# First steps of a fused AdaLN, decay-attention and expert block: zero multiplications on TensorE, another order of loads, and the experts' gate row made apart

## The diff under test

On TensorE, 12 multiplications of a tile of zeros stand first and 5 more behind the wait for silu(c); the turn of group 0 goes ahead of the modulation columns. The row product of step 0 is cut from 512 to 256 columns (ga alone), and that of sb moves behind the gates of step 0. The loads of both queues have another order: the decay input goes behind the first third of wmod, the last half of wmod is issued behind the normalised rows of group 0, and x of group 1 waits for the value weight. The third weight's high and low parts, and the statistics of groups 1 and 2, come later on ScalarE and VectorE. The experts' gate row gb goes to DRAM and back by transfers of its own, later, under a semaphore of its own, and VectorE makes it at the end of step 1.

```diff
--- before.py
+++ after.py
@@ -248,6 +248,7 @@
         s_modout = sem("mod_rows_out")
         s_ga = sem("ga_broadcast_in")
         s_mb = sem("mod_broadcast_in")
+        s_gb = sem("gb_broadcast_in")
         s_w1 = sem("w1_in")
         s_w2 = sem("w2_in")
         s_b2 = sem("b2_in")
@@ -388,16 +389,17 @@
 
             load_x(0, 0)
             load_attn_w(1)
+            load_attn_w(0)
+            sp.wait_ge(s_attnw[1], 16)
             load_x(1, 1)
-            load_attn_w(0)
-            load_x(2, 0)
             load_attn_w(2)
             for dst, src in ((gcol, ln_gamma), (bcol, ln_beta), (rw, router_w), (rb, router_b.partition_broadcast(P)),
                              (b1c, b1)):
                 sp.dma_start(dst[:], src).then_inc(s_small, 16)
-            load_attn_w(3)
-            for g in range(3, XFIRST):
+            for g in range(2, XFIRST):
                 load_x(g, g % 2)
+                if g == 2:
+                    load_attn_w(3)
 
             mod_rows = mod_dram.rearrange("b (j d) -> b j d", j=4)
             sp.wait_ge(s_modrow, 1)
@@ -406,12 +408,10 @@
             sp.dma_start(MB[:, :, 0, :], mod_rows[:, 0, :].partition_broadcast(P)).then_inc(s_ga, 16)
             for g in range(XFIRST, XFIRST + 2):
                 load_x(g, g % 2)
-            sp.wait_ge(s_modrow, 2)
             sp.wait_ge(s_modr2, 2)
-            sp.dma_start(mod_rows[:, 1:4, :], modr[:, 1:4, :]).then_inc(s_modout, 16)
+            sp.dma_start(mod_rows[:, 1:3, :], modr[:, 1:3, :]).then_inc(s_modout, 16)
             sp.wait_ge(s_modout, 32)
             sp.dma_start(MB[:, :, 1:3, :], mod_rows[:, 1:3, :].partition_broadcast(P)).then_inc(s_mb, 16)
-            sp.dma_start(GB[:], mod_rows[:, 3, :].partition_broadcast(P)).then_inc(s_mb, 16)
 
             def store_x1(g):
 
@@ -431,8 +431,12 @@
             store_x1(0)
             for g in range(XFIRST + 2, GROUPS):
                 load_x(g, g % 2)
+            sp.wait_ge(s_modrow, 2)
+            sp.dma_start(mod_rows[:, 3, :], modr[:, 3, :]).then_inc(s_modout, 16)
+            sp.wait_ge(s_modout, 48)
+            sp.dma_start(GB[:], mod_rows[:, 3, :].partition_broadcast(P)).then_inc(s_gb, 16)
             store_x1(1)
-            sp.wait_ge(s_mb, 32)
+            sp.wait_ge(s_gb, 16)
             for g in range(GROUPS):
                 store_rows(g)
                 if has(g + 2):
@@ -576,7 +580,7 @@
 
                 q = g % 2
                 if g == 0:
-                    pool.wait_ge(s_mb, 16 * 2)
+                    pool.wait_ge(s_mb, 16)
                 pool.wait_ge(s_xn2, TG * g + TG)
                 for t in range(TG):
                     pool.tensor_tensor(xn2[q][:, t, :], xn2[q][:, t, :], MB[:, g // GPB, 2, :], ALU.mult)\
@@ -686,11 +690,10 @@
         @block.scalar
         def _(act):
             wmod_k = wmod.rearrange("(k p) n -> p k n", p=P)
-            act.dma_start(lamraw[:], beta_ch).then_inc(s_beta, 16)
             act.dma_start(ct[:], cT).then_inc(s_beta, 16)
             act.dma_start(wm[:, :, 0:2 * D], wmod_k[:, :, 0:2 * D]).then_inc(s_mod_in, 16)
-            act.dma_start(wm[:, :, 2 * D:4 * D], wmod_k[:, :, 2 * D:4 * D]).then_inc(s_modga_in, 16)
-            act.dma_start(wm[:, :, 4 * D:], wmod_k[:, :, 4 * D:]).then_inc(s_modrest_in, 16)
+            act.dma_start(lamraw[:], beta_ch).then_inc(s_beta, 16)
+            act.dma_start(wm[:, :, 2 * D:3 * D], wmod_k[:, :, 2 * D:3 * D]).then_inc(s_modga_in, 16)
             act.wait_ge(s_beta, 32)
             act.activation(lam[:], lamraw[:], ACT.Sigmoid).then_inc(s_lam, 1)
             act.activation(sct[:], ct[:], ACT.Silu).then_inc(s_sct, 1)
@@ -787,10 +790,11 @@
 
             attn_w_hi(1)
             x_normed(0)
+            act.dma_start(wm[:, :, 3 * D:], wmod_k[:, :, 3 * D:]).then_inc(s_modrest_in, 16)
             attn_w_hi(0)
-            attn_w_hi(2)
             h_rows(0)
             h_hi(0)
+            attn_w_hi(2)
             for s in range(GROUPS):
                 if has(s - 4):
                     h2_turned(s - 4)
@@ -815,10 +819,10 @@
                 if s < GROUPS - 1:
                     gate_of(s)
                 if s == 0:
-                    act.wait_ge(s_modrow, 1)
+                    act.wait_ge(s_modps, 2)
                     act.activation(modr[:, 1, :], psum[0:B, BO, D:2 * D], ACT.Identity).then_inc(s_modr2, 1)
                 if s == 1:
-                    act.wait_ge(s_modps, 2)
+                    act.wait_ge(s_modps, 3)
                     act.activation(modr[:, 2, :], psum[0:B, BH, 0:D], ACT.Identity, bias=1.0).then_inc(s_modr2, 1)
 
             h2_turned(GROUPS - 4)
@@ -1040,11 +1044,20 @@
                     pe.matmul(psum[:, b, :], whi[:, 0, 0, 0:P], whi[:, 0].rearrange("p k d -> p (k d)"), start=True,
                               stop=True)
 
-            mod_columns()
+            def spin_zeros(n):
+
+                for _ in range(n):
+                    pe.matmul(psum[:, BN, 0:P], zeros[:, 0:P], zeros[:, 0:P], start=True, stop=True)
+
+            pe.wait_ge(s_zeros, 1)
+            spin_zeros(12)
+            pe.wait_ge(s_sct, 1)
+            spin_zeros(5)
             pe.wait_ge(s_pc, 4)
             turn_xn(0)
+            mod_columns()
             pe.wait_ge(s_modga_in, 16)
-            mod_rows(BO, 2, 2).then_inc(s_modps, 1)
+            mod_rows(BO, 2, 1).then_inc(s_modps, 1)
             for s in range(GROUPS):
                 if s == 0:
                     pe.wait_ge(s_wlo, 1)
@@ -1067,6 +1080,8 @@
                     turn_h2(s - 3)
                 if s == 0:
                     pe.wait_ge(s_modrest_in, 16)
+                    pe.wait_ge(s_modrow, 1)
+                    mod_rows(BO, 3, 1, D).then_inc(s_modps, 1)
                     mod_rows(BH, 4, 1)
                 if s == 1:
                     mod_rows(BH, 5, 1, D).then_inc(s_modps, 1)
@@ -1454,7 +1469,7 @@
 
                 q, b = g % 2, g // GPB
                 v.wait_ge(s_mv["h"], TG * (g + 1))
-                v.wait_ge(s_mb, 16 * 2)
+                v.wait_ge(s_mb, 16)
                 v.wait_ge(s_h2, TG * (g - 1))
                 for t in range(TG):
                     v.scalar_tensor_tensor(out=xn2[q][:, t, :], in0=x1[q][:, t, :], scalar=mv[q][:, KIND["h"], t, 0:1],
@@ -1483,20 +1498,22 @@
                 v.tensor_tensor(W2lo[0][:, half, :], W2raw[:, half, :], f32(W2hi[0][:, half, :]), ALU.subtract)\
                     .then_inc(s_w2lo, WP // 2)
 
-            for g in range(2):
-                x_stats(g)
-                means("x", g)
+            x_stats(0)
+            means("x", 0)
             attn_w_lo(0, 1)
             attn_w_lo(1, 0)
+            x_stats(1)
+            means("x", 1)
             mod_columns()
-            attn_w_lo(2, 2)
-            x_stats(2)
-            means("x", 2)
             h_lo(0)
             attention_gate_row()
             for s in range(GROUPS - 1):
                 states(s)
                 y_product(s)
+                if s == 0:
+                    attn_w_lo(2, 2)
+                    x_stats(2)
+                    means("x", 2)
                 if has(s - 1):
                     gated(s - 1)
                 if has(s - 4):
@@ -1507,8 +1524,6 @@
                 means("y", s)
                 if has(s + 1):
                     h_lo(s + 1)
-                if s == 1:
-                    second_gate_row()
                 if s == GROUPS - 4:
                     best(GATE_PARTS[0], 0)
                 if s == GROUPS - 3:
@@ -1525,6 +1540,8 @@
                     means("x", s + 3)
                 if has(s - 1):
                     means("h", s - 1)
+                if s == 1:
+                    second_gate_row()
 
             states(GROUPS - 1)
             y_product(GROUPS - 1)
```

## What the kernel has to compute

```python
mod = (_silu(L0_c) @ L0_wmod).reshape(L0_c.shape[0], 6, 1, -1)
sa, ca, ga, sb, cb, gb = (mod[:, 0], mod[:, 1], mod[:, 2], mod[:, 3], mod[:, 4], mod[:, 5])
ga = (2 * (ga >= 0) - 1) * jnp.maximum(jnp.abs(ga), 0.25)
gb = (2 * (gb >= 0) - 1) * jnp.maximum(jnp.abs(gb), 0.25)
h = _layernorm(x, axis=-1) * (1 + ca) + sa
x = x + ga * _L0_attn_ref(h, ...)   # q, v, silu gate; y = q * scan(v, sigmoid(beta)); LN(y) * gate @ Wo.T
h = _layernorm(x, axis=-1) * (1 + cb) + sb
x = x + gb * _L0_ffn_ref(h, ...)    # top 2 of 8 experts, capacity 1.2, gelu
```

## The kernel as it stood

| | us |
|---|---|
| median of 3 runs | 610.62 |
| lowest, highest | 609.55, 613.65 |
| the profiled execution's own time | 611.16 |
| its span in the trace | 609.4 |
| PE (TensorE) busy | 571.7 (94%) |
| DVE (VectorE) busy | 455.9 (75%) |
| ACT (ScalarE) busy | 270.9 (44%) |
| POOL (GpSimd) busy | 337.9 (55%) |

### One profiled run, no edit

The page is one execution under the profiler, slowest core; times in us unless marked ns, Lnnn a source line. Parts: engine busy times, 40 slices in busy tenths (PEclk is TensorE's granted clock), DMA queues, the critical chain, the costliest instruction groups (busy, mean ns, idle before and its releaser), DMA issues.

```text
span 609.4 us, 11867 instructions
## 1 busy us (share of the span) xinstructions
PE 571.7 (94%) x4187; PEld 540.3 (89%) x4187; DVE 455.9 (75%) x1084; ACT 270.9 (44%) x486; POOL 337.9 (55%) x358
## 2 busy tenths in 40 slices
PE   4989999999876999999999999999999999999993
PEld 2778889999675899899999989989989989998993
DVE  2798888898878887786777687877669765786643
ACT  4666767775344554352343261444244433244200
POOL 5358887778544625545535757455666553342333
PEclk9999999999975999999999999999999999999998
DMA  7247652243323826634734755654574662342223
GB/s 261 88 158 214 212 197 76 100 158 103 117 42 78 291 66 151 155 60 84 194 81 80 205 115 96 179 125 79 110 212 79 158 144 42 74 72 27 27 29 36
DMA packets 55027, 72.78 MB, mean 119 GB/s; under 512 B 9128, under 2 KB 45868, under 8 KB 54832
## 3 DMA queue, kind: packets, MB, share of 16 engines
q0 software_dynamic: 17488, 31.16, 26.9%
q1 hardware_dynamic: 36368, 39.16, 20.0%
q10 hardware_dynamic: 1104, 1.58, 0.7%
HBM read 47.84 MB, written 24.04 MB: 118 GB/s over the span
## 4 chain that ended last, share of the span: by engine, by line
PE 63%; DVE 10%; issue 2%; POOL 1%; ACT 1%; DVEq 0%; ACTq 0%; POOLq 0%
PE psum L343 20%; PE psum L345 19%; PE psum L344 19%; PE psum L1137 3%; DVE glo L1721 2%; DVE W1lo L1704 1%; DVE ghi L1719 1%; PE psum L1124 1%; DVE ohlo L1601 1%; PE psum L941 1%; PE psum L1000 1%; DVE yu L1689 1%; ACT hThi L866 0%; DVE W1lo L1477 0%; DVE csum L1579 0%
## 5 line engine op out<-in xcount | busy, mean ns | idle before, releaser
L664 POOL DMA_INDIRECT out<-yb,sidx x77 | 122.2, 1587 | 173.3 <-DVE yb L1693 140.5
L875 ACT ACTIVATE g<-psum,b1c 128x512 f32<-128x512 f32 (+2 forms) x168 | 102.0, 612 | 127.5 <-PE psum L345 124.1
L343 PE MATMUL psum<-W2hi,ghi 128*128 128x256 f32 (+1 forms) x536 | 151.8, 283 | 0.7 <-DVE yu L1689 0.7
L345 PE MATMUL psum<-W2hi,glo 128*128 128x256 f32 (+1 forms) x536 | 151.5, 283 | 0.0
L344 PE MATMUL psum<-W2lo,ghi 128*128 128x256 f32 (+1 forms) x536 | 151.2, 282 | 0.0
L343 PE MATMUL psum<-hThi,W1hi 128*128 128x384 f32 (+3 forms) x344 | 120.2, 349 | 1.6 <-DVE hTlo L1658 1.4
L344 PE MATMUL psum<-hTlo,W1hi 128*128 128x384 f32 (+3 forms) x344 | 117.7, 342 | 0.0
L345 PE MATMUL psum<-hThi,W1lo 128*128 128x384 f32 (+3 forms) x344 | 117.7, 342 | 0.0
L649 POOL DMA_INDIRECT xg<-token_rows,gidx x80 | 91.6, 1145 | 34.7 <-issue 34.0
L1721 DVE TENSOR_TENSOR glo<-g,ghi 128x512 fp32r<-128x512 f32 (+2 forms) x168 | 100.8, 600 | 5.8
L343 PEld LDWEIGHTS psum<-W2hi,ghi 128*128 128x128 f32 (+1 forms) x536 | 101.1, 189 | 1.5 <-DVE yu L1689 1.3
(11 more groups left out here) (195 smaller groups left out, 973.9 us busy)
## 6 DMA issues: line engine op xcount, KB each, us to landing
W1raw<-w SPq DMA_DIRECT2D x8, 1024.0 KB, 6.1
W2raw<-w SPq DMA_DIRECT2D x8, 1024.0 KB, 5.7
X<-x SPq DMA_DIRECT2D x16, 256.0 KB, 3.3
out<-x SPq DMA_DIRECT2D x16, 256.0 KB, 2.3
token_rows<-GB SPq DMA_DIRECT2D x16, 256.0 KB, 3.2
token_rows<-h SPq DMA_DIRECT2D x16, 256.0 KB, 2.6
wm<-wmod ACTq DMA_DIRECT2D x3, 512.0 KB, 9.0
out<-zeros SPq DMA_DIRECT2D x1, 1280.0 KB, 5.4
```

The costliest lines, as they stand in the source:

```text
L343: eng.matmul(dst, lh, rh, start=(i == 0), stop=False)
L345: mm = eng.matmul(dst, ll, rh, start=False, stop=(i == n - 1))
L664: pool.indirect_dma_start(out=out, out_offset=bass.IndirectOffsetOnAxis(ap=sidx[:, e, t:t + 1].bitcast(U32), axis=0), in_=yb[:, t, :], in_ ...
L875: act.activation(g32[m % NG][:, 0:n], psum[:, m % 4, 0:n], ACT.Gelu_apprx_tanh, bias=b1c[:, e, m:m + 1]).then_inc(s_gelu, 1)
```

## Timing with the edit

The kernel now needs 1.1% more time.

| | before | changed |
|---|---|---|
| median of 13 runs, us | 610.58 | 617.74 |
| lowest, highest | 609.55, 613.84 | 615.20, 622.69 |
| span of the profiled execution | 609.4 | 616.8 |
| mean granted clock of that execution | 0.978 | 0.964 |

The ratio is 1.0112, with a 95% interval of 1.0089 to 1.0136: the changed kernel is slower by about 1.1%, and these two sets of runs do not overlap. The kernel before was run again beside the experiments: its median was 613.61 us (609.43 to 616.03, 31 runs) beside the first four of them and 611.71 us (609.84 to 615.33, 19 runs) beside the last two. The ratio of an experiment is that of the means, against those runs and not against 610.58 us.

What follows compares the result with a forecast made beforehand. TensorE is nearly always busy once step 0 runs, so savings before its first projection bound the gain. Projection 1.3 us earlier, perhaps 0.5 from the broadcast, less VectorE work: 1 to 2.5 us saved, 609.0 us, range 606.0 to 611.8.

Steps and rivals of the forecast that it cites:

- late decay input: Before step 0: queued behind the 512 KB load, it delays sigmoid and silu; normalised rows near 10.3 us, not 8.15.
- warm once, warm for good: TensorE before step 0: zeros from the start warm it; columns take about 1.8 us, not 3.54, transposes 0.5.
- the gate row made apart: Ahead of the first projection: frees some 2.5 us of TensorE and brings the row's broadcast forward.
- the earlier broadcast: Gate row's broadcast, brought forward by making the row apart: worth perhaps 0.5 us later on.
- same work in step 1: Second gate row in step 1: its work stays the same; no cost of its own given.
- VectorE work moved into step 0: Third weight's low part and group 2 statistics: 1.7 us of VectorE moved from idle time, given back.
- The prediction's own way to a slower kernel: Late decay input and VectorE work in step 0 outweigh the warm clock: 612 us; slower by over 1% had chance 0.02.
- nothing change behind the first steps: Everything after the first steps: no change in time.

## Afterwards

### Why the prediction was wrong

The prediction was 609.0 us, within 606.0 to 611.8, with the change a little faster. The kernel took 617.74 us, against 610.58 before, a ratio of 1.0112.

**The main cause.** TensorE ran the first 24 projection matmuls, those of step 0, at half rate. They were 0.21 us apart and not 0.11, at a granted clock of 0.50 (1.2 GHz), and from the first start to the last they took 5.04 us and not 2.69: 2.35 us lost. The clock had fallen in an idle gap of 2.0 us that the change opened in front of them. In the kernel before, TensorE was busy without a gap from 9.01 us on, and its last work ahead of the projections, a row product of 512 columns, ended at 16.85 us, 0.17 us before the first of them. It took 3.41 us, where a warm engine took 1.88, and yet the projections behind it ran at full rate: this work had warmed the engine just in time. The change halved it and sped it up, to 1.03 us, and nothing took its place. When more zeros filled the idle stretches (24 and not 12 in front, 9 behind the row product), with nothing else touched, the granted clock was 1.00 up to 38 us and the projections were 0.12 us apart. The scans with which VectorE begins its work of a step began 3.6 us earlier in step 1, 1.3 us of it because the projections began earlier, at 15.40 us. The prediction had the late decay input in its sum and put that start at 15.7 us, so what its sum lacked up to there is the half rate. This kernel took 613.25 us and not 617.74, and its ratio, to runs of the kernel before beside it, was 1.0019 and not 1.0112: 4.5 us by the medians, 5.7 us by the ratios. By step 4 its scans were 3.4 us ahead of the changed kernel's; the rest lies behind the attention steps, which is taken up below.

**The step that failed: warm once, warm for good.** The prediction said that zeros from the start would warm the engine and that the columns would then take 1.8 us. It did not ask what TensorE does between being warm and being needed. The zeros ended at 6.1 us and the engine stood idle until 8.6 us. The five zeros issued then, mostly at a clock of 0.50, took 2.36 us and held the transposes back until 10.73 us, though the normalised rows were ready at 10.03. The transposes took 1.06 us and not 0.5, and the columns 2.14. With the gaps filled these took 0.63 and 1.85 us. The h rows began at 14.12 us and not near 13.1, and the first projection at 16.67 us and not 15.7. The Trainium skill says in TensorE: Matmul & The Clock Gate, Part 1, that "the default state is throttled, and activity releases the throttle"; by that rule, each idle stretch puts the gain at risk, and here a clock of 0.50 came in or right behind each of the three.

**Neither leaving the zeros out nor adding them alone helps.** Without them, all else as changed, the projections were again 0.21 us apart, now on an engine that had not become warm before them, and the kernel took 616.89 us, a ratio of 1.0071. With the zeros alone in the old kernel, the warm engine finished its row product at 13.0 us and not at 16.9, stood idle for 4 us, and had its clock at 0.50 for the projections. In that profiled execution step 4's scans began 2.4 us later than in the kernel before; the ratio over ten runs was 1.0014, not separable from 1.

**The term that was read with the wrong sign: the gate row made apart.** The prediction counted 2.5 us of TensorE freed ahead of the first projection as a gain. That work was not on the path: the projections waited for the split h rows, which came at 16.88 us, as the product ended at 16.85. It cost nothing and kept the engine busy. Nor did the earlier broadcast bring the 0.5 us forecast for it: it was issued at 19.6 us and not 20.0, and GpSimd, which had waited 1.0 us for it, no longer did, but began its work with it at 27.9 us and not 26.2, behind other work that came later. The row product's other half, moved behind the gates of step 0, now is on the path: the row products there take 1.89 us and not 1.03, 0.86 us more, and the prediction had no term for it.

**The step that was passed over: where in the step the second gate row stands.** The prediction's "same work in step 1" was true, and it was the place that counted. Before, its 1.8 us on VectorE filled the wait for the output products, which the residual (x plus the attention's output) needs. Now VectorE waits 1.03 us for those, and does the row later, straight before the scans of step 2. From scans to scans step 1 became 1.1 us longer, TensorE's gap in step 2 grew from 1.6 to 2.7 us, the clock fell to 0.50 behind it, and step 2 became 1.2 us longer; step 3 then gave 0.7 us back. With the row put back alone, steps 1, 2 and 3 took 10.24, 8.33 and 9.21 us, as in the kernel before, and no stretch at 0.50 stood in step 2. That kernel took 616.88 us, a ratio of 1.0064 (1.0033 to 1.0094), which the runs alone hardly tell from 1.0112 (1.0089 to 1.0136). Why step 3 is shorter behind a long step 2, no run says.

**What was right.** The late decay input did move the normalised rows: they were ready at 10.03 us, against 10.3 forecast and 8.15 before. Loaded first again, with all else as changed, it let the first projection begin at 13.96 us, 2.7 us earlier, and the later projections alone were at half rate (4.01 us from first start to last). That kernel took 615.24 us, a ratio of 1.0021 (0.9982 to 1.0061), about as low as with the gaps filled. So the late input ate 2.7 of the 3.1 us by which the other changes brought the start forward. It explains why nothing was there to pay for the losses; the losses against the kernel before lie elsewhere, since even with the late input the first projection came 0.35 us earlier than there. Early decay input and filled gaps together were not tried. VectorE work moved into step 0 cost little: with both repairs (the gaps filled with zeros, the second gate row at its old place), step 0 took 1.13 us more than before, of which 0.86 us are the row product. The prediction's own way to a slower kernel, 612 us by the late input and this VectorE work, was thus not the one that came.

**The account up to step 4.** First projection -0.35 us, projections at half rate +2.35, the rest of step 0 up to its row products +0.28, row products +0.86, gate row in step 1 +1.11, lower clock in step 2 +1.24, step 3 -0.70. The sum is +4.79 us, which is the delay of step 4's scans, and 3.59 us of it are TensorE at half rate. With both repairs the kernel took 611.54 us, a ratio of 1.0001 (0.9973 to 1.0028).

**Behind the attention steps, and what stays open.** The prediction had nothing change behind the first steps, but in the two profiled executions 3 us more were lost between the last scans and the routing's prefix sums: 27.0 us before, 30.0 after. No instruction there was changed. In the eight profiled executions the time of this stretch follows its mean granted clock: 26.2 us at 1.00 (with the second gate row put back, and with both repairs), 26.5 at 0.94 (gaps filled), 27.0 at 0.89 (the kernel before), 30.0 at 0.82 (the changed kernel) and at 0.81 (decay input first), 30.3 at 0.77 (zeros alone) and 31.2 at 0.73 (no zeros). So TensorE at half rate goes with these 3 us too. Why the clock is lower there for longer in some executions stays open: runs of one kernel differ in it, as the kernel before has runs near 610 us with a mean granted clock of 0.982 to 0.984 and runs near 614 us with 0.972 to 0.977. Whether the changed start makes the longer form likelier was not tried.

### What to carry to other kernels

Before taking work away from in front of a hot loop on TensorE, look at what the engine does in the last microseconds before the loop: off-path work that ends just as the operands arrive can be what warms the engine, and shortening it can turn into an idle gap and a loop at half rate. The zeros here brought the whole loop to full rate only when they reached up to its first matmul. And small work on another engine is placed by the wait that it can fill, not by the step in which it stands: 1.8 us of it cost nothing in one slot and over 1 us, with a clock drop behind it, in another.

### What the runs showed of the hardware

Idle gaps of 2.0, 2.5 and 2.7 us in the changed kernel each had a granted clock of 0.50 in them or right behind, while gaps of 1.6 us in step 2 of four kernels were not. The length of a gap does not settle it alone. In the routing of the kernel with both repairs, the clock stayed at 1.00 behind a gap of 2.16 us at 172.3 us, and fell at 182.6 us, behind another of 3.19 us. In the kernel before, the clock fell at 170.2 us, with no gap above 0.5 us in the 10 us ahead. And with the decay input loaded first it fell 1.3 us after TensorE had begun again behind its gap of 2.2 us.

The printed clock did not tell of a cold start: with the zeros left out it was 1.00 from 0 to 42 us, and matmuls of 256 columns were 0.21 us apart up to 22.4 us and 0.12 us after 24.5 us. The first clock record of that trace stands at 23.3 us, and 1.00 is printed ahead of it for want of one; in the kernel before it stands at 16.55 us, just ahead of the first projection. The Trainium skill warns in TensorE: Matmul & The Clock Gate, Seeing it yourself, that the clock events in a trace are not fully to be trusted. The records that these two traces have agree with the spacing of the matmuls; what misled is the stretch ahead of the first one, and there the spacing of equal matmuls was the safer reading.

A transfer of 1 KB that was issued behind one of 512 KB on the same queue landed 5.0 us after its issue, and 2.4 us after it when it was issued first.
